# The last output tile summed by token halves in two PSUM banks, in a residual linear layer with LoRA

### Which function is being tuned?

```python
# x: (8, 512, 2048) f32; adapter_ids: (8,); base_weight: (2048, 2048)
# lora_A_w: (32, 16, 2048); lora_B_w: (32, 2048, 16)
result = jnp.einsum('bsd,od->bso', x, base_weight) + base_bias
A = lora_A_w[adapter_ids]
Bw = lora_B_w[adapter_ids]
h = jnp.einsum('bsd,brd->bsr', x, A)
result = result + jnp.einsum('bsr,bor->bso', h, Bw)
return x + result
```

### What was edited?

The last tile's products are reordered. TensorE first does its LoRA product and its first 13 chunks at full width (512 columns) in bank 7. The last three chunks, nine products, are then done twice at 256 columns: for the first 256 tokens into bank 7, and for the other 256 tokens into bank 0, which starts a new sum there. After the first half VectorE takes it out of bank 7; then it writes bank 7's second half, with bias and x, to the stage buffer, and when the last products are done it adds bank 0's second half to that. The stores of the two halves are issued as before, by SyncE and ScalarE, on the same counts of `taken`. GpSimd waits, ahead of the store of tile 4 and later ones, for the store that last used the stage buffer.

```diff
--- before.py
+++ after.py
@@ -27,6 +27,7 @@
 
 EARLY = BANKS - 1
 H_BANK = BANKS - 1
+TAIL_BANK = 0
 HALF = CHUNKS // 2
 PIECE = HALF * P
 EARLY_W = EARLY * P
@@ -36,6 +37,8 @@
 RAW = 6
 RING = 6
 STAGE = 4
+
+TAIL = 3
 
 
 COPIES, H_ROWS = 4, 2 * RANK
@@ -134,6 +137,8 @@
         g_lo_done = sem("g_lo_done")
         early_summed = sem("early_summed")
         taken = sem("taken")
+        first_half_summed = sem("first_half_summed")
+        rest_taken = sem("rest_taken")
 
         def width(i):
             return EARLY_W if i < CHUNKS else PIECE
@@ -191,6 +196,8 @@
                                     bass.IndirectOffsetOnAxis(row_index[:, 1:2], 0)).then_inc(b_landed, DMA)
             for n in range(TILES - 1):
                 pool.wait_ge(taken, n + 1)
+                if n >= STAGE:
+                    pool.wait_ge(stored[n % STAGE], DMA * (n // STAGE))
                 pool.dma_start(out_t[n], stage[:, n % STAGE, :]).then_inc(stored[n % STAGE], DMA)
             for i in range(STAGE):
                 pool.wait_ge(stored[i], DMA * len(range(i, TILES - 1, STAGE)))
@@ -285,10 +292,16 @@
                 dve.wait_ge(w_used, late_piece(n, 1) + 1)
                 dve.wait_ge(stored[n % STAGE], DMA * (n // STAGE))
                 take(n, 0, S)
+            n = TILES - 1
+            second = stage[:, n % STAGE, S // 2:S]
+            dve.wait_ge(first_half_summed, 1)
+            dve.wait_ge(stored[n % STAGE], DMA * (n // STAGE))
+            take(n, 0, S // 2)
+            nc.vector.scalar_tensor_tensor(second, banks[n % BANKS][:, S // 2:S], bias_sb[:, n:n + 1],
+                                           x_raw[:, n, S // 2:S], ALU.add, ALU.add).then_inc(rest_taken, 1)
+            dve.wait_ge(rest_taken, 1)
             dve.wait_ge(w_used, PIECES)
-            dve.wait_ge(stored[(TILES - 1) % STAGE], DMA * ((TILES - 1) // STAGE))
-            take(TILES - 1, 0, S // 2)
-            take(TILES - 1, S // 2, S)
+            nc.vector.tensor_tensor(second, banks[TAIL_BANK][:, S // 2:S], second, ALU.add).then_inc(taken, 1)
 
         @block.tensor
         def _(pe):
@@ -368,7 +381,7 @@
             for n in range(EARLY):
                 add_lora(n, False, True).then_inc(early_summed, 1)
 
-            for n in range(EARLY, TILES):
+            for n in range(EARLY, TILES - 1):
                 if n >= BANKS:
                     pe.wait_ge(taken, n - BANKS + 1)
                 add_lora(n, True, False)
@@ -380,6 +393,33 @@
                         for k in (HI_HI, LO_X, LO_W):
                             last = product(n, i, col, c, k, False, c == CHUNKS - 1 and k == LO_W)
                     last.then_inc(w_used, 1)
+
+            n = TILES - 1
+            pe.wait_ge(taken, n - BANKS + 1)
+            add_lora(n, True, False)
+            for half in range(2):
+                i = late_piece(n, half)
+                pe.wait_ge(lo_done, LO["w", i])
+                for col in range(HALF - half * TAIL):
+                    for k in (HI_HI, LO_X, LO_W):
+                        last = product(n, i, col, half * HALF + col, k, False, False)
+                if half == 0:
+                    last.then_inc(w_used, 1)
+            for side, bank in ((0, n % BANKS), (1, TAIL_BANK)):
+                if side == 1:
+                    pe.wait_ge(taken, TAIL_BANK + BANKS + 1)
+                first, end = side * S // 2, (side + 1) * S // 2
+                for c in range(CHUNKS - TAIL, CHUNKS):
+                    col = c - HALF
+                    for k in (HI_HI, LO_X, LO_W):
+                        ws = w_lo if k == LO_W else w_hi
+                        xs = x_lo if k == LO_X else x_hi
+                        last = pe.matmul(banks[bank][:, first:end], ws[:, i % RING, col * P:(col + 1) * P],
+                                         xs[:, c, first:end], start=(side == 1 and c == CHUNKS - TAIL and k == HI_HI),
+                                         stop=(c == CHUNKS - 1 and k == LO_W))
+                if side == 0:
+                    last.then_inc(first_half_summed, 1)
+            last.then_inc(w_used, 1)
 
     return nc
 
```

### What does the profiler show before the change?

How to read it: one execution, slowest core, us unless ns; L and a number is a source line. 1 busy time by engine, 2 the same in 40 slices (tenths; PEclk the granted TensorE clock), 3 DMA queues, 4 the chain that set the end, 5 groups by cost and what they waited for, 6 DMA issues and landing times.

```text
span 194.9 us, 2238 instructions; the slowest of 8 cores (193.9 to 194.9 us)
## 1 busy us (share of the span) xinstructions
PE 190.7 (98%) x840; PEld 156.8 (80%) x840; DVE 65.2 (33%) x75; ACT 46.6 (24%) x54; POOL 14.0 (7%) x27
## 2 busy tenths in 40 slices
PE   7999999999999999999999999999999999999993
PEld 5788888888888888888888888888888888888882
DVE  0657544950592012226716050230606041100101
ACT  2365616810922210232022222210122220000000
POOL 0000510300000000001511010000101010010100
PEclk9999999999999999999999999999999999999999
DMA  5997999999145233113771607153101001010101
GB/s 127 260 306 248 351 309 315 316 304 330 79 141 182 108 108 104 41 73 108 267 215 59 217 27 184 58 161 112 54 0 54 3 0 54 0 54 0 55 2 54
DMA packets 9210, 26.50 MB, mean 136 GB/s; under 512 B 1280, under 2 KB 1680, under 8 KB 9072
## 3 DMA queue, kind: packets, MB, share of 16 engines
q1 hardware_dynamic: 7344, 20.91, 34.4%
q0 software_dynamic: 1424, 5.12, 7.5%
q10 hardware_dynamic: 432, 0.33, 0.5%
HBM read 22.16 MB, written 4.19 MB: 135 GB/s over the span
## 4 chain that ended last, share of the span: by engine, by line
PE 98%; DVE 0%; DVEq 0%; issue 0%
PE bank L300 90%; PE bank L316 3%; PE bank L312 2%; PE bank L309 2%; PE bank L308 2%; DVE stage L234 0%; DVEq L84 0%; DVEq L289 0%; DVEq L288 0%
## 5 line engine op out<-in xcount | busy, mean ns | idle before, releaser
L300 PE MATMUL bank<-x_hi,w_hi 128*128 128x512 f32 x256 | 85.6, 391 | 0.0
L300 PE MATMUL bank<-x_lo,w_hi 128*128 128x512 f32 x256 | 85.2, 389 | 0.0
L300 PE MATMUL bank<-x_hi,w_lo 128*128 128x512 f32 x256 | 85.1, 389 | 0.0
L300 PEld LDWEIGHTS bank<-x_hi,w_hi 128*128 128x128 f32 x256 | 48.3, 189 | 10.2 <-issue 0.2
L300 PEld LDWEIGHTS bank<-x_lo,w_hi 128*128 128x128 f32 x256 | 48.0, 188 | 10.0
L300 PEld LDWEIGHTS bank<-x_hi,w_lo 128*128 128x128 f32 x256 | 48.0, 188 | 10.0
L218 ACT CAST w_hi<-w_raw 128x1024 fp32r<-128x1024 f32 (+1 forms) x33 | 33.0, 1000 | 86.9 <-PE bank L300 81.1
L275 DVE TENSOR_TENSOR w_lo<-w_raw,w_hi 128x1024 fp32r<-128x1024 f32 (+1 forms) x33 | 37.8, 1161 | 24.4 <-ACT w_hi L218 24.4
L234 DVE SCALAR_TENSOR_TENSOR stage<-bank,bias_sb,x_raw 128x512 f32<-128x512 f32 (+1 forms) x17 | 11.9, 718 | 77.3 <-PE bank L300 74.3
L194 POOL DMA_DIRECT2D out_t<-stage x15 | 8.2, 545 | 137.1 <-DVE stage L234 136.1
L255 DVE TENSOR_TENSOR x_lo<-x_raw,x_hi 128x512 fp32r<-128x512 f32 x15 | 10.3, 686 | 1.2 <-ACT x_hi L211 1.1
(11 more groups left out here) (25 smaller groups left out, 15.5 us busy)
## 6 DMA issues: line engine op xcount, KB each, us to landing
w_raw<-w_late SPq DMA_DIRECT2D x18, 512.0 KB, 4.7
w_raw<-w_early SPq DMA_DIRECT2D x15, 448.0 KB, 11.7
x_raw<-x_t SPq DMA_DIRECT2D x16, 256.0 KB, 12.3
out_t<-stage POOLq DMA_DIRECT2D x15, 256.0 KB, 2.8
w_raw<-w_early SPq DMA_DIRECT2D x1, 256.0 KB
w_raw<-w_early ACTq DMA_DIRECT2D x1, 192.0 KB, 4.3
out_t<-stage SPq DMA_DIRECT2D x1, 128.0 KB, 1.8
out_t<-stage ACTq DMA_DIRECT2D x1, 128.0 KB, 1.7
```

The costliest lines, as they stand in the source:

```text
L300: return pe.matmul(banks[n % BANKS][:], ws[:, i % RING, col * P:(col + 1) * P], xs[:, c, :], start=start, stop=stop)
```

### What were the times without the change?

| | |
|---|---|
| time of three executions | 218.47, 196.85, 218.83 us (median 218.47) |
| the profiled execution's own time | 196.85 us |
| its span, slowest core (core 2) | 194.9 us (cores: 193.9 to 194.9) |
| TensorE matmul busy | 190.7 us, 98% of the span, 840 products |
| TensorE weight load busy | 156.8 us, 80%, 840 loads |
| VectorE busy | 65.2 us, 33% |
| ScalarE busy | 46.6 us, 24% |
| granted TensorE clock, mean by core | 0.998 to 1.000 |
| chain that ended last | 98% TensorE |

### What was expected?

TensorE was taken to bound the last tile, with VectorE and the stores following; 1.0 - 0.42 - 0.1, about 0.5 us more than the profiled 196.85 us, gave 197.3 us, range 196.1 to 198.5 us.

### Faster or slower?

The kernel needs nearly the same time, 0.44% less.

The changed kernel is faster by 0.44%: ratio to the kernel before 0.9956, 95% interval 0.9939 to 0.9974. These figures are from the executions near 196 us: 196.09, 196.10, 196.12 and 196.18 us where the kernel before took 196.85, 196.86 and 197.15 us; the other five after (217.71 to 218.10 us, in which two or four cores showed a mean granted clock of 0.86) and the other six before (218.47 to 219.47 us) are left out. The step between the medians, from 196.86 to 196.11 us, is 0.75 us, somewhat less than the 0.44% of the ratio. The prediction said 197.3 us.

What follows compares the result with a forecast made beforehand.

Steps and rivals of the forecast that it cites:

- a step that the prediction put at nothing: GpSimd's waits ahead of its stores: cost nothing, since VectorE already waits for the same store before filling the buffer.
- the price of the doubled weight loads: Last tile on TensorE: nine products of 512 columns become eighteen of 256, weights loaded twice; about 1.0 us more.
- the other reading: Last tile's half products: loads hide fully beside 256 columns, eighteen steps stay at 2.05 us, kernel ends at 196.3 us.
- one operation of 256 columns behind the last product in place of two: VectorE after the last product: the two take 0.88 us together, one is left; 0.42 us off.
- The other two VectorE operations: VectorE in the last tile: adding the first bank's second half, some 0.45 us, hides beside TensorE's second side.
- the last store alone: End of the kernel: the first half's store leaves well before, so the last store runs alone; 0.1 us off.

### Why was the prediction wrong?

The prediction came out 1.2 us too high and on the wrong side: it forecast 197.3 us from 196.85, half a microsecond slower, and the kernel takes 196.11 us where it took 196.86, 0.75 us faster. Two causes of nearly the same size make up the gain: a shorter tail behind the last product, 0.38 us in the trace and a ratio to the kernel before of 0.9983 when the reordering was run without GpSimd's wait, and eleven more instructions on GpSimd, 0.36 us in the execution's time less its span (1.95 to 1.59 us in the profiled executions) and a ratio of 0.9983 when the wait was run alone. The span runs from the first to the last instruction, so the second part lies outside it.

The measured time lies just inside the low end of the stated range of 196.1 to 198.5 us. That is luck: the shorter tail by itself would give 196.5 us, and the rest came from a step that the prediction put at nothing. The miss of 1.2 us adds up as 0.92 us for the loads (1.0 forecast, 0.08 in the changed kernel), 0.36 us for GpSimd's instructions and 0.04 us for VectorE, less 0.1 us for the last store.

**The step that failed: the price of the doubled weight loads.** The prediction took about 1.0 us for doing nine products of 512 columns as eighteen of 256 with a load each, because a load is shown with 0.19 us and begins when the product before it begins. It took the duration of one load for something near the least distance between two, and put the step between 0.15 and 0.19 us. The full products of the kernel before could not show otherwise: they start 0.227 us apart, further than one load is long. The trace after shows half products starting every 0.12 us under loads that still last 0.19 us each. With TensorE's products reordered and nothing else, VectorE began 0.10 us later than before, 11.16 against 11.06 us after the tile's first product. Eighteen steps of 0.12 us are 2.16 us where nine of 0.227 us were 2.04. With all 432 products of the last nine tiles halved the kernel took 3.5 us more, not the 66 us of a step of 0.19 us. The prediction had named the other reading (loads that hide fully, 196.3 us) as the strongest way to a faster time, and for the tail that was nearly right.

The Trainium skill ("TensorE: Matmul & The Clock Gate", section "Back-to-back issue gap") gives 262 cycles at 2.4 GHz for 256 columns and 518 for 512 as the gap of isolated products, which is 109 and 216 ns. The traces have 120 and 227 ns at the full granted clock, 11 ns above both. The same section of the Trainium skill gives a sustained 131 ns for 512 columns in a stream of loads and products, and that is not seen here, where the stream keeps 227 ns.

**What the prediction had right: VectorE.** It took 0.42 us off for one operation of 256 columns behind the last product in place of two. Measured from the start of VectorE's work behind the last product to ScalarE's issue, it is 0.50 us now (192.00 to 192.50) and was 0.96 us (191.94 to 192.90): 0.46 us off. With 0.08 us more ahead of it (11.14 against 11.06 us) that is the 0.38 us. The other two VectorE operations hide as forecast, but with nothing to spare: they end at 191.84 us and the last product's bar at 191.85 us, and the chain of waits runs through them.

**A small term that gave nothing: the last store alone.** The prediction gave 0.1 us to a store without its neighbour. ScalarE's store landed in 1.7 us both times, and from its issue to the end of the span are 2.0 us both times.

**The step that was missing: GpSimd's instructions.** The prediction said that the new wait of GpSimd costs nothing, since VectorE has already waited for the same store. As an ordering that holds: the last tile behaves the same with and without it. But the wait adds eleven instructions to GpSimd's program, and something was gained by their number. A block of instructions was loaded 1.5 us after the last instruction of the kernel before (196.4 us, span 194.9 us); with eleven more instructions it is loaded inside the run, near 172 us in the changed kernel. Time less span is 1.50 to 1.60 us in all 41 executions with the eleven instructions (three kernels, the changed one among them) and 1.88 to 2.02 us in all 73 without them whose spans are on record (four kernels, the one before among them). Eleven idle waits at the start of GpSimd's program, on a count already reached, gave ratio 0.9982; the real wait alone gave 0.9983. What it waits for plays no part that can be seen.

That the late block itself holds up the end is the reading that fits; no run shows the end of the program instruction by instruction, so this last link is argued. Shown are that eleven more instructions are the cause, whatever they do, that the block moves, and the 0.4 us. How few would do is not known.

The Trainium skill ("Runtime: NRT & Kernel Launch", section "Instruction fetch mechanics") says that the sequencer streams blocks of 16 KiB on a queue of its own and that crossing a boundary is mostly hidden. Queue 8 agrees: it has 16 KB packets (7 packets, 0.11 MB), and with the late products halved it loaded 10 while time less span stayed at 1.97 to 1.98 us. Queue 14, the one that moved with GpSimd's instructions, differs: it has 8 KB packets (3 packets, 0.02 MB), and its block behind the end goes with 0.4 us more.

### What carries over to other kernels?

The duration of a weight load in the trace is no lower bound for the distance between products: look for the smallest distance seen, and where the shape has none, count with the columns first. Splitting the last products so that VectorE's work hides beside them cost about 0.1 us and gave 0.46 us; it may be worth trying where an engine works alone behind the last product. The split side must last as long as the work that is to hide: here nine products of 256 columns just covered two operations of VectorE. Where two kernels differ by tenths of a microsecond, compare time less span as well as the spans, and look in the DMA queues for instruction blocks behind the last instruction: here eleven instructions that order nothing moved the time by 0.4 us.

### What did the runs show of the hardware that was not expected?

Half products of fp32r with 256 columns start every 0.120 us, full ones every 0.227 us, at the full granted clock, with a weight load of 128 columns for each. Where the granted clock is 0.81, a tile takes 12.60 us for 48 full products and 12.80 us for 96 half ones, against 10.88 and 11.52 us at the full clock: the price of halving falls from 0.64 to 0.20 us a tile. Both grow by less than the clock falls, by 1.16 and 1.11 times where the clock is 1.23 times slower.

GpSimd's block of instructions is loaded behind the end of the program or within it depending on eleven instructions, and the time outside the span is 1.9 to 2.0 us in the one case and 1.5 to 1.6 us in the other.
